# Transposed-score mask as a POOL select on the exponentials, head norm by Newton rounds on POOL, batch loop unrolled

## Chip, cores and metric

One core of one Trainium2 chip runs the kernel. The metric is the device time of one execution in microseconds (us). Times are compared between runs of both kernels on the same chip.

The engines are named as the profile names them: PE (TensorE matmul), PEld (its weight loads), DVE (VectorE), ACT (ScalarE), POOL (GpSimd), SP (SyncE, which issues DMAs). Each has its own queue and works it off in order; semaphores join them.

## What is computed

The input is x, of shape (4, 512, 512): 4 batches of 512 tokens. After a layernorm comes causal self-attention with 16 heads of 32, then a residual, a second layernorm, and a linear layer whose operands are rounded to fp8 and back in blocks of 128, then a second residual. The parts that the change touches:

```
def rmsnorm(x, w):                       # per head, over its 32 elements
    var = mean(square(x), axis=-1)
    return (x * rsqrt(var + 1e-6)) * w

q, k = rope(rmsnorm(q, q_gamma)), rope(rmsnorm(k, k_gamma))
mask   = q_idx >= k_idx                  # causal
scores = where(mask, q @ k.T / sqrt(32), -1e30)
out    = softmax(scores) @ v
```

## The kernel before

**Tiling.** Work goes in 16 steps, s = 4b + hg: four batches b, and in each four head groups hg of four heads (128 columns of q, k and v). 512 tokens are four tiles t of 128. The fp32 products are made of high and low fp32r parts.

**One step on PE** (`body` of the tensor block) has two halves. The first interleaves the projection for step s+2 (`project`, lines 386 to 388) with the untransposed scores of step s (`scores`, lines 413 and 418), from which DVE takes row maxima (`row_max`). At its fifth place stand the transposes of the rotated q and k of step s+1 (`transpose_qk`, line 399). Behind it, `attend(s - 1, ...)` finishes the previous step: probabilities times v (pv) and probabilities times ones (dn), line 462, for units 4 to 9.
The second half makes the transposed scores in ten units v = 0 to 9 (`t_scores`). A unit fills one of two PSUM banks `tp`: first a bf16 matmul of the identity with `mask_k` (line 437), which writes 0 or -1e30 into the diagonal blocks (one block for units 0 to 3, two for units 4 to 9), then the key-query matmuls (line 442) on top. ACT turns the bank into `prob[:, v, :]` by Exp (line 634), which frees it for unit v+2. Between the pairs of units stands other work (`slot_work`): out projection of the batch before at hg 0 and 1, transposes of the next batch's h at hg 1, and the fp8 linear layer of the batch before at hg 2 and 3. Behind unit 5 comes the pv product of units 0 to 3, which starts when four exponentials of the step are done (`attend` waits on `s_exp`) and, by `s_att`, when DVE has taken the previous step's result; the dn product of units 0 to 3 ends the step.

**One step on POOL** (`body` of the gpsimd block), in this order: at hg 0 `ln_power(b + 1)`; at hg 2 `ffn_power(b - 1)` (the reciprocal root for the second layernorm of the batch before); at hg 2 and 3 `round_fp8` twice; `cos_part(s + 2)`, which waits for the copy of the projected q and k; at hg 0 of batches 1 to 3 `att_lo(s - 1)`, which waits for ACT's high part; `sin_part(s + 2)`; `head_norm(s + 2)`; and at hg 1 to 3 `att_lo(s - 1)`. `head_norm` raises the 128x32 mean squares to the power -0.5 in one instruction (`power`, line 1011) and multiplies q and k by the result (line 1031). PE needs it for the transposes of the next step.

**DVE** keeps an order of its own: row maxima, with the fp8 quantisation (`ffn_quant`) woven in at hg 2 and 3, the sums of squares, `normalise(s - 1)`, sums of the linear layers. At hg 2, `ffn_shift(b - 1)` stands right behind the first row maximum and waits for `ffn_power`.

**Loop.** `batches` writes out batch 0 and batch 3, and runs batches 1 and 2 as a hardware loop over b on every engine.

Of the kernel before, what the change touches and what calls it, by code (L numbers as in the profile page):

```python
# [7 lines left out]
ALU = mybir.AluOpType  # L8
# [4 lines left out]
BF16 = mybir.dt.bfloat16  # L13
I32 = mybir.dt.int32

P = 128
B, N, D = 4, 512, 512
HD = 32
HALF = HD // 2
HG = P // HD  # L20
G = D // P
TT = N // P
QKV_G = 3 * P
SPLIT_ROWS = 3 * HD
SHIFT_ROW = SPLIT_ROWS
LN_EPS = 1e-5
RMS_EPS = 1e-6
THETA = 10000.0
NEG = -1e30
FP8_MAX = 448.0  # L30
FP8_MIN_NORMAL = 2.0 ** -6


ROUND_4BIT = 1.5 * 2.0 ** 20
EXPONENT_BITS = 0x7F800000
SM_SCALE = 1.0 / float(np.sqrt(HD))
# [6 lines left out]
ST_UNITS = ([[(j, 0, 0)] for j in range(HG)]  # L43
            + [[(j, 1, 0), (j, 3, N - P)] for j in range(HG)]
            + [[(j, 2, 0), (j + 1, 2, N // 2)] for j in (0, 2)])
NST = len(ST_UNITS)
# [29 lines left out]
def build_program(nc, x, w_qkv, w_out, q_gamma, k_gamma, w_ffn, rope, out):  # L76
    with ExitStack() as ctx:
        def sb(name, shape, dt=F32):
            return ctx.enter_context(nc.sbuf_tensor(name, shape, dt))
# [4 lines left out]
        def sem(name):  # L84
            return ctx.enter_context(nc.semaphore(name))
# [9 lines left out]
        ident = sb("ident", [P, P])  # L95
        ident_bf = sb("ident_bf", [P, P], BF16)
        mask_q = sb("mask_q", [P, P], BF16)
        mask_k = sb("mask_k", [P, P], BF16)
        ones = sb("ones", [P, HD])
        wait_v = sb("wait_v", [P, 1])  # L100
        half_neg = sb("half_neg", [P, 2 * HG * TT])
# [13 lines left out]
        v = sb("v", [P, G, TT, P])  # L115
        rot = sb("rot", [P, TT, 2 * P])
        tmp = sb("tmp", [P, TT, 2 * P])
        ss = sb("ss", [P, 2 * HG * TT])
        ssv = sb("ssv", [P, 2 * HG * TT])
        rs = sb("rs", [P, 2 * HG * TT])  # L120
        table = tmp[:, 0, 0:2 * TT * HD].rearrange("p (c t n) -> p c t n", c=2, t=TT)
        gamma = tmp[:, 1, 0:2 * HD].rearrange("p (i n) -> p i n", i=2)
        qkT_hi = sb("qkT_hi", [P, 2, N], F32R)
# [2 lines left out]
        k_stack = sb("k_stack", [P, 2, HG, N], F32R)  # L126
# [62 lines left out]
        s_sq = sem("squares_ready")  # L189
        s_ss = sem("square_sums")  # L190
        s_ssv = sem("mean_squares")
        s_rrs = sem("head_rstd")
        s_cos = sem("cos_part")
        s_sin = sem("sin_part")
        s_rsum = sem("rotated")
# [14 lines left out]
        s_dr = sem("den_reciprocal")  # L210
        s_db = sem("den_broadcast")
        s_att = sem("att_ready")
        s_att_hi = sem("attT_hi_ready")
        s_att_lo = sem("attT_lo_ready")
        s_x1l = sem("residual_loaded")
# [24 lines left out]
        def f(ap):  # L240
            return ap.bitcast(F32)
# [11 lines left out]
        def batches(eng, body):  # L253

            body(0, True, False)
            with eng.Fori(1, B - 1) as b:
                body(b, False, False)
            body(B - 1, False, True)

        def sin_part(eng, s):  # L260

            raw = qk[:].rearrange("p t (i j n) -> p t i j n", i=2, j=HG)
            t4 = tmp[:].rearrange("p t (i j n) -> p t i j n", i=2, j=HG)
            eng.wait_ge(s_ss, s + 1)
            for i in range(2):
                for h in range(2):
                    src = raw[:, :, i, :, (1 - h) * HALF:(2 - h) * HALF]
                    sin = rope_s[:, i, :, h * HALF:(h + 1) * HALF].unsqueeze(2).to_broadcast([P, TT, HG, HALF])
                    eng.tensor_tensor(t4[:, :, i, :, h * HALF:(h + 1) * HALF], src, sin, ALU.mult).then_inc(s_sin, 1)
# [60 lines left out]
        def _(pe):  # L330
# [96 lines left out]
            def t_scores(s, hg, v, more1):  # L427
                if v == 0:
                    pe.wait_ge(s_m, 16 * (s + 1))
                if v < 2 and more1:  # L430
                    pe.wait_ge(s_qk_lo, 2 * (s + 1) + v + 1)
                else:
                    pe.wait_ge(s_exp, NST * s + v - 1)
                bank = tp[v % 2]
                q_st, k_st = q_stack[0:SHIFT_ROW + 1, hg % 2], k_stack[0:SHIFT_ROW + 1, hg % 2]
                n, step = len(ST_UNITS[v]), max(1, ST_UNITS[v][-1][2] // P)
                pe.matmul(bank[:].rearrange("p (a n) -> p a n", n=P)[:, 0:(n - 1) * step + 1:step, :],  # L437
                          ident_bf[:], mask_k[:].unsqueeze(1).to_broadcast([P, n, P]), start=True, stop=False,
                          skip_group_check=True)
                for j, kt, lo in ST_UNITS[v]:  # L440
                    width = N - kt * P
                    mm = pe.matmul(bank[:, lo:lo + width], k_st[:, j, kt * P:(kt + 1) * P],  # L442
                                   q_st[:, j, kt * P:N], start=False, stop=True,
                                   skip_group_check=True)
                mm.then_inc(s_T, 1)

            def attend(s, hg, units, need, first_chunk, last_chunk, sums=(False, True)):

                pe.wait_ge(s_exp, NST * s + need)
                if first_chunk and not (isinstance(s, int) and s == 0):  # L450
                    pe.wait_ge(s_att, s)
                by_kt = {}
                for u in units:
                    for j, kt, lo in ST_UNITS[u]:
                        by_kt.setdefault(kt, []).append((u, j, lo))
                for sum_only in sums:
                    dst = dn if sum_only else pv
                    for n, (kt, parts) in enumerate(by_kt.items()):
                        for u, j, lo in parts:
                            c = slice(j * HD, (j + 1) * HD)  # L460
                            lhs = ones[:] if sum_only else v[:, hg, kt, j * HD:(j + 1) * HD]
                            mm = pe.matmul(dst[c, kt * P:N], lhs, prob[:, u, lo:lo + N - kt * P],  # L462
                                           start=(kt == 0), stop=(last_chunk and n == len(by_kt) - 1),
                                           skip_group_check=True)
                if True in sums:
                    mm.then_inc(s_pv, 1)
# [280 lines left out]
        def _(dve):  # L747
# [23 lines left out]
            def square_sums(s):  # L771
                dve.wait_ge(s_sq, s + 1)
                dve.tensor_reduce(ss[:], tmp[:].rearrange("p t (h n) -> p (t h) n", n=HD), AX.X, ALU.add).then_inc(s_ss, 1)
                dve.wait_ge(s_ss, s + 1)
                dve.tensor_scalar(ssv[:], ss[:], 1.0 / HD, RMS_EPS, ALU.mult, ALU.add).then_inc(s_ssv, 1)  # L775

            def rotated(s):
                dve.wait_ge(s_sin, 4 * (s + 1))
# [230 lines left out]
        def _(pool):  # L1009
            def power(dst, src, done):  # L1010
                pool.tensor_tensor(dst, src, half_neg[:, 0:src.shape[-1]], ALU.pow).then_inc(done, 1)  # L1011
# [11 lines left out]
            def head_norm(s):  # L1023
                pool.wait_ge(s_ssv, s + 1)
                if not (isinstance(s, int) and s == 0):
                    pool.wait_ge(s_rope, s)
                power(rs[:], ssv[:], s_rrs)
                pool.wait_ge(s_rsum, s + 1)
                pool.wait_ge(s_rrs, s + 1)
                r = rot[:].rearrange("p t (h n) -> p (t h) n", n=HD)  # L1030
                pool.tensor_tensor(r, r, rs[:].unsqueeze(2).to_broadcast([P, 2 * HG * TT, HD]), ALU.mult).then_inc(s_rope, 1)

# [18 lines left out]
            def ffn_power(p):  # L1051
                pool.wait_ge(s_fst, 9 * (p + 1))
                power(f_rs[:], f_var[:], s_frs)

            def body(b, first, last):
                for hg in range(G):
                    s = 4 * b + hg
                    if hg == 0 and not last:
                        ln_power(b + 1)
                    if hg == 2 and not first:  # L1060
                        ffn_power(b - 1)
                    t = 2 * (hg - 2)
                    if hg >= 2 and not first:
                        round_fp8(b - 1, t)
                        round_fp8(b - 1, t + 1)
                    if not (last and hg >= 2):
                        cos_part(s + 2)
                    if hg == 0 and not first:
                        att_lo(s - 1, (hg - 1) % G)
                    if not (last and hg >= 2):  # L1070
                        sin_part(pool, s + 2)
                    if not (last and hg >= 2):
                        head_norm(s + 2)
                    if hg > 0:
                        att_lo(s - 1, (hg - 1) % G)

            def step(ins, count=[0]):
                count[0] += 1
                ins.then_inc(s_pool_c, 1)
                pool.wait_ge(s_pool_c, count[0])  # L1080
# [8 lines left out]
            step(pool.memset(mask_q[:], 0.0))  # L1089
            step(pool.affine_select(mask_q[:], mask_q[:], pattern=[[-1, P]], compare_op=ALU.is_ge, fill=NEG,  # L1090
                                    base=0, channel_multiplier=1))
            step(pool.memset(mask_k[:], 0.0))
            step(pool.memset(f(k_stack[SHIFT_ROW:SHIFT_ROW + HD, :, :, :]), 1.0))
            pool.affine_select(mask_k[:], mask_k[:], pattern=[[1, P]], compare_op=ALU.is_ge, fill=NEG,
                               base=0, channel_multiplier=-1).then_inc(s_const, 1)
            pool.wait_ge(s_fold, 6)
            for g in range(2):
                cos_part(g)
# [25 lines left out]
```

## Time and profile before

| | us |
|---|---|
| median of 3 runs | 578.76 |
| lowest and highest run | 576.45, 582.31 |
| the profiled execution | 578.59 |
| its span, first to last instruction | 576.4 |
| PE busy | 490.5 |
| DVE busy | 390.1 |
| POOL busy | 273.0 |
| ACT busy | 214.6 |

The profiled execution took 578.59 us, of which 576.4 us lie between the first and the last instruction. The mean granted clock of PE over it was 0.93 of full speed. Step 1 begins at about 91 us, and step 15 ends at about 522 us, which leaves a start of 91 us and a tail of 54 us around the steady part. A busy share counts an engine's instructions wherever they lie; what the next section gives is the order in which single instructions wait for each other.

### The profile page before, as it was taken

Reading aid. Unit: us, or ns where it says so; the run is one execution under the profiler, and the core shown is the slowest. Engines: PE = TensorE matmul, PEld = TensorE weight load, DVE = VectorE, ACT = ScalarE, POOL = GpSimd, SP = SyncE. Lnnn points to the kernel's source line nnn. Section 1 sums busy time; section 2 is a strip of 40 time slices with the busy share of each in tenths; the row PEclk is TensorE's granted clock in tenths of the full one; section 3 lists DMA queues with packets and bytes.
Section 4 is the critical chain, followed back from the end, with each engine's and each line's share of the span. In section 5 each row is a group of like instructions: output and inputs, shape, how many; then the busy total and the mean of one; then the engine's idle time right before and its main releaser. Section 6 shows DMA issues by size and latency. Waiting matters only on the chain.

```text
span 576.4 us, 9354 instructions
## 1 busy us (share of the span) xinstructions
PE 490.5 (85%) x3248; PEld 344.6 (60%) x3248; DVE 390.1 (68%) x674; ACT 214.6 (37%) x446; POOL 273.0 (47%) x189
## 2 busy tenths in 40 slices
PE   2773959999998999999898999999999968789245
PEld 2763737685765777666575867575767634446133
DVE  4987595656657575878576576878646656763795
ACT  3440145645344326343324454444342333232200
POOL 3185072629363645484808182747454732211250
PEclk9997768999999999999999999999999997879757
DMA  8206132312353030303532121214331312102001
GB/s 295 80 6 175 40 75 96 89 48 66 79 192 97 5 97 11 89 24 93 179 121 51 47 64 41 71 35 132 115 88 31 81 37 75 38 19 92 0 0 73
DMA packets 30251, 43.90 MB, mean 76 GB/s; under 512 B 7296, under 2 KB 10752, under 8 KB 30208
## 3 DMA queue, kind: packets, MB, share of 16 engines
q1 hardware_dynamic: 28112, 40.04, 24.9%
q10 hardware_dynamic: 2096, 3.28, 1.6%
q8 instruction: 28, 0.46, 0.3%
q14 instruction: 15, 0.12, 0.1%
HBM read 13.80 MB, written 4.19 MB: 31 GB/s over the span
## 4 chain that ended last, share of the span: by engine, by line
PE 65%; DVE 17%; ACT 5%; issue 4%; DMA 3%; SPq 2%; POOL 2%; ACTq 0%; DVEq 0%; POOLq 0%
PE gp L386 7%; PE gp L388 6%; PE sp L418 6%; PE pv L462 6%; PE gp L387 6%; PE dn L462 6%; PE tp L442 5%; PE tp L437 3%; DVE rowmax L797 3%; ACT prob L634 2%; SPq L287 2%; PE sp L413 2%; PE tp L399 2%; DVE scl L824 2%; PE sp L500 2%
## 5 line engine op out<-in xcount | busy, mean ns | idle before, releaser
L797 DVE TENSOR_REDUCE rowmax<-sp 128x1 f32<-128x384 f32 (+3 forms) x176 | 112.4, 640 | 85.9 <-PE sp L418 85.5
L634 ACT ACTIVATE prob<-tp 128x512 f32<-128x512 f32 x160 | 87.9, 601 | 77.0 <-PE tp L442 74.5
L386 PE MATMUL gp<-wqkv_hi,hT_hi 128*128 128x384 f32 x256 | 93.1, 364 | 14.0 <-DVE wffn_lo L893 6.3
L418 PE MATMUL sp<-k_stack,q_stack 96*128 96x128 f32 (+3 forms) x256 | 88.8, 400 | 0.0
L388 PE MATMUL gp<-wqkv_hi,hT_lo 128*128 128x384 f32 x256 | 88.7, 347 | 0.0
L387 PE MATMUL gp<-wqkv_lo,hT_hi 128*128 128x384 f32 x256 | 88.6, 346 | 0.0
L1011 POOL TENSOR_TENSOR rs<-ssv,half_neg 128x32 f32<-128x32 f32 x16 | 87.7, 5478 | 0.6 <-DVE ssv L775 0.5
L1021 POOL TENSOR_TENSOR rot<-qk,rope_c 128x512 f32<-128x512 f32 x32 | 40.5, 1287 | 97.5 <-ACT qk L614 96.2
L442 PE MATMUL tp<-q_stack,k_stack 97*128 97x512 f32 (+3 forms) x256 | 74.3, 373 | 0.0
L614 ACT COPY qk<-gp 128x256 f32<-128x256 f32 x64 | 23.9, 374 | 124.7 <-PE gp L388 119.7
L386 PEld LDWEIGHTS gp<-wqkv_hi,hT_hi 128*128 128x128 f32 x256 | 50.8, 199 | 27.2 <-issue 19.0
L413 PE MATMUL sp<-mask_q,ident_bf 128*128 128x128 bf16 (+2 forms) x176 | 45.9, 261 | 13.3 <-DVE rowmax L797 6.6
L387 PEld LDWEIGHTS gp<-wqkv_lo,hT_hi 128*128 128x128 f32 x256 | 50.8, 198 | 2.5
L437 PE MATMUL tp<-mask_k,ident_bf 128*128 128x256 bf16 (+1 forms) x160 | 42.9, 268 | 11.0 <-ACT prob L634 8.0
L388 PEld LDWEIGHTS gp<-wqkv_hi,hT_lo 128*128 128x128 f32 x256 | 50.1, 196 | 0.0
L462 PE MATMUL pv<-prob,v 128*32 128x256 f32 (+3 forms) x512 | 46.8, 463 | 1.7 <-DVE att L814 1.7
L418 PEld LDWEIGHTS sp<-k_stack,q_stack 96*128 96x128 f32 x256 | 47.8, 208 | 0.7
L462 PE MATMUL dn<-prob,ones 128*32 128x256 f32 (+3 forms) x512 | 46.9, 464 | 0.0
L442 PEld LDWEIGHTS tp<-q_stack,k_stack 97*128 97x128 f32 x256 | 44.7, 205 | 0.2
L413 PEld LDWEIGHTS sp<-mask_q,ident_bf 128*128 128x128 bf16 x176 | 17.2, 98 | 45.4 <-issue 21.7
L1045 POOL TENSOR_TENSOR attT_lo<-att,attT_hi 128x512 fp32r<-128x512 f32 x16 | 20.5, 1281 | 45.9 <-ACT attT_hi L638 45.9
L437 PEld LDWEIGHTS tp<-mask_k,ident_bf 128*128 128x128 bf16 x160 | 15.7, 98 | 44.1 <-ACT prob L634 27.4
(156 smaller groups left out, 840.1 us busy)
## 6 DMA issues: line engine op xcount, KB each, us to landing
q_stack<-qkT_hi SPq DMA_DIRECT2D x128, 64.0 KB, 2.0
k_stack<-qkT_hi SPq DMA_DIRECT2D x128, 64.0 KB, 2.0
q_stack<-qkT_lo SPq DMA_DIRECT2D x64, 64.0 KB, 2.0
k_stack<-qkT_lo SPq DMA_DIRECT2D x64, 64.0 KB, 2.0
x<-in_L_attn_x SPq DMA_DIRECT2D x4, 1024.0 KB, 5.6
out<-x SPq DMA_DIRECT2D x16, 256.0 KB, 2.0
xh<-in_L_attn_x ACTq DMA_DIRECT2D x3, 1024.0 KB, 6.2
prob<-in_L_attn_w_qkv SPq DMA_DIRECT2D x3, 576.0 KB, 7.5
```

What stands on the lines that cost most here:

```text
L386: pe.matmul(dst, a_hi[:, i, :], w_hi[:, i], start=(i == 0), stop=False)
L387: pe.matmul(dst, a_hi[:, i, :], w_lo[:, i], start=False, stop=False)
L388: mm = pe.matmul(dst, a_lo[:, i, :], w_hi[:, i], start=False, stop=(i == G - 1))
L413: pe.matmul(bank[:, 0:n * width].rearrange("p (j n) -> p j n", n=width)[:, :, t * P:width], ident_bf[:], mask_q[:].unsqueeze(1).to_broadca ...
L418: mm = pe.matmul(bank[:, lo:lo + width], q_st[:, j, t * P:(t + 1) * P], k_st[:, j, 0:width], start=False, stop=True, skip_group_check=True)
L437: pe.matmul(bank[:].rearrange("p (a n) -> p a n", n=P)[:, 0:(n - 1) * step + 1:step, :], ident_bf[:], mask_k[:].unsqueeze(1).to_broadcast( ...
L442: mm = pe.matmul(bank[:, lo:lo + width], k_st[:, j, kt * P:(kt + 1) * P], q_st[:, j, kt * P:N], start=False, stop=True, skip_group_check=True)
L462: mm = pe.matmul(dst[c, kt * P:N], lhs, prob[:, u, lo:lo + N - kt * P], start=(kt == 0), stop=(last_chunk and n == len(by_kt) - 1), skip_g ...
L634: act.activation(prob[:, v, :], tp[v % 2][:], ACT.Exp, scale=SM_SCALE).then_inc(s_exp, 1)
L797: dve.tensor_reduce(m[:, heads[0]:heads[-1] + 1, t], src, AX.X, ALU.max).then_inc(s_max, 1)
L1011: pool.tensor_tensor(dst, src, half_neg[:, 0:src.shape[-1]], ALU.pow).then_inc(done, 1)
L1021: pool.tensor_tensor(r[:, :, i], raw[:, :, i], cos, ALU.mult).then_inc(s_cos, 1)
```

## The change

Three things are changed.

1. `mask_k` and its matmul (line 437) go. The key-query matmul starts the bank itself. In their place POOL zeroes the masked exponentials in SBUF, by one `affine_select` per unit (`zero_future`): 10 per step, 160 in all, on a 128x128 block for units 0 to 3 and on two such blocks for units 4 to 9. It waits for the exponential of its unit, and `attend` now waits for `s_causal`, which counts the selects, where it waited for `s_exp`.
2. The head norm's power instruction becomes 13 small POOL instructions on 128x32: a first guess by integer arithmetic on the bits, and three Newton rounds of four instructions, each waiting for the one before. `ss` is scaled by -0.5/32 on DVE for this, and that instruction takes over a wait on `s_rope`.
3. The loop over batches 1 and 2 is written out on every engine.

```diff
@@ batches
-            with eng.Fori(1, B - 1) as b:
+            for b in range(1, B - 1):
                 body(b, False, False)
@@ t_scores
-                n, step = len(ST_UNITS[v]), max(1, ST_UNITS[v][-1][2] // P)
-                pe.matmul(bank[:].rearrange("p (a n) -> p a n", n=P)[:, 0:(n - 1) * step + 1:step, :],
-                          ident_bf[:], mask_k[:].unsqueeze(1).to_broadcast([P, n, P]), start=True, stop=False,
-                          skip_group_check=True)
-                for j, kt, lo in ST_UNITS[v]:
+                for i, (j, kt, lo) in enumerate(ST_UNITS[v]):
                     width = N - kt * P
                     mm = pe.matmul(bank[:, lo:lo + width], k_st[:, j, kt * P:(kt + 1) * P],
-                                   q_st[:, j, kt * P:N], start=False, stop=True,
+                                   q_st[:, j, kt * P:N], start=(i == 0), stop=True,
@@ attend
-                pe.wait_ge(s_exp, NST * s + need)
+                pe.wait_ge(s_causal, NST * s + need)
@@ square_sums
+                if not (isinstance(s, int) and s == 0):
+                    dve.wait_ge(s_rope, s)
-                dve.tensor_scalar(ssv[:], ss[:], 1.0 / HD, RMS_EPS, ALU.mult, ALU.add).then_inc(s_ssv, 1)
+                dve.tensor_scalar(ssv[:], ss[:], -0.5 / HD, -0.5 * RMS_EPS, ALU.mult, ALU.add).then_inc(s_ssv, 1)
@@ head_norm
-                power(rs[:], ssv[:], s_rrs)
+                at = (1 + 4 * RSQRT_ROUNDS) * s - 1
+                pool.tensor_scalar(rs[:].bitcast(I32), ssv[:].bitcast(I32), -0.5, RSQRT_SEED,
+                                   ALU.mult, ALU.add).then_inc(s_nr, 1)
+                for r in range(RSQRT_ROUNDS):
+                    pool.wait_ge(s_nr, at + 4 * r + 2)
+                    pool.tensor_tensor(nr[:], rs[:], rs[:], ALU.mult).then_inc(s_nr, 1)
+                    pool.wait_ge(s_nr, at + 4 * r + 3)
+                    pool.tensor_tensor(nr[:], nr[:], ssv[:], ALU.mult).then_inc(s_nr, 1)
+                    pool.wait_ge(s_nr, at + 4 * r + 4)
+                    pool.tensor_scalar(nr[:], nr[:], 1.5, None, ALU.add).then_inc(s_nr, 1)
+                    pool.wait_ge(s_nr, at + 4 * r + 5)
+                    pool.tensor_tensor(rs[:], rs[:], nr[:], ALU.mult).then_inc(s_nr, 1)
                 pool.wait_ge(s_rsum, s + 1)
-                pool.wait_ge(s_rrs, s + 1)
+                pool.wait_ge(s_nr, at + 2 + 4 * RSQRT_ROUNDS)
@@ new in the gpsimd block
+            def zero_future(s, v):
+                pool.wait_ge(s_exp, NST * s + v + 1)
+                n, step = len(ST_UNITS[v]), max(1, ST_UNITS[v][-1][2] // P)
+                blocks = prob[:, v, :].rearrange("p (a n) -> p a n", n=P)[:, 0:(n - 1) * step + 1:step, :]
+                pool.affine_select(blocks, blocks, pattern=[[0, n], [1, P]], compare_op=ALU.is_ge, fill=0.0,
+                                   base=0, channel_multiplier=-1).then_inc(s_causal, 1)
@@ body of the gpsimd block
                     if not (last and hg >= 2):
                         sin_part(pool, s + 2)
+                    for v_ in range(4):
+                        zero_future(s, v_)
                     if not (last and hg >= 2):
                         head_norm(s + 2)
+                    for v_ in range(4, NST):
+                        zero_future(s, v_)
                     if hg > 0:
                         att_lo(s - 1, (hg - 1) % G)
```

The POOL queue in step 12 (batch 3, hg 0), which was written out before as well. `rot<-qk,rope_c` is `cos_part`, `tmp<-qk,rope_s` is `sin_part`, `rs` is the head norm's factor. Before:

```order
L1021 TENSOR_TENSOR rot<-qk,rope_c 128x4x128 [waits qk_transposed,qk_copied]
L1021 TENSOR_TENSOR rot<-qk,rope_c 128x4x128
L1045 TENSOR_TENSOR attT_lo<-att,attT_hi 128x512 [waits attT_hi_ready]
L269 TENSOR_TENSOR tmp<-qk,rope_s 128x4x4x16 [waits square_sums]
L269 TENSOR_TENSOR tmp<-qk,rope_s 128x4x4x16 x3
L1011 TENSOR_TENSOR rs<-ssv,half_neg 128x32 [waits qk_ready,mean_squares]
L1031 TENSOR_TENSOR rot<-rot,rs 128x1024 [waits head_rstd,rotated]
```

And in the changed kernel (the second and third Newton round left out of the rows, each four more rows like those from L1033 to L1039):

```order
L1022 TENSOR_TENSOR rot<-qk,rope_c 128x4x128 [waits qk_transposed,qk_copied]
L1022 TENSOR_TENSOR rot<-qk,rope_c 128x4x128
L1057 TENSOR_TENSOR attT_lo<-att,attT_hi 128x512 [waits attT_hi_ready]
L272 TENSOR_TENSOR tmp<-qk,rope_s 128x4x4x16 [waits square_sums]
L272 TENSOR_TENSOR tmp<-qk,rope_s 128x4x4x16 x3
L1071 AFFINE_SELECT prob<-prob 128x128 [waits exp_done] x4
L1029 TENSOR_SCALAR rs<-ssv 128x32 [waits qk_ready,mean_squares]
L1033 TENSOR_TENSOR nr<-rs 128x32 [waits rsqrt_step]
L1035 TENSOR_TENSOR nr<-nr,ssv 128x32 [waits rsqrt_step]
L1037 TENSOR_SCALAR nr<-nr 128x32 [waits rsqrt_step]
L1039 TENSOR_TENSOR rs<-rs,nr 128x32 [waits rsqrt_step]
```

The first four selects stand behind `cos_part`, `att_lo` and `sin_part`, and ahead of the head norm.

The end of step 13 and the beginning of step 14 on POOL (batch 3, hg 1 to hg 2) in the changed kernel, from the last Newton instruction on:

```order
L1039 TENSOR_TENSOR rs<-rs,nr 128x32 [waits rsqrt_step]
L1043 TENSOR_TENSOR rot<-rot,rs 128x1024 [waits rsqrt_step,rotated]
L1071 AFFINE_SELECT prob<-prob 128x2x128 [waits exp_done] x6
L1057 TENSOR_TENSOR attT_lo<-att,attT_hi 128x512 [waits attT_hi_ready]
L1012 TENSOR_TENSOR f_rs<-f_var,half_neg 128x4 [waits ffn_ln_step]
```

Before, `attT_lo` and `f_rs` followed the multiplication of `rot` directly; six selects have come between.

## Rows read from the trace of the kernel before

**Rows 1.** The page's busy times: us, share of the span, instructions.

```profile
PE 490.5 (85%) x3248; PEld 344.6 (60%) x3248; DVE 390.1 (68%) x674; ACT 214.6 (37%) x446; POOL 273.0 (47%) x189
```

**Rows 2.** The page's chain that ended last: shares of the span by engine.

```profile
PE 65%; DVE 17%; ACT 5%; issue 4%; DMA 3%; SPq 2%; POOL 2%; ACTq 0%; DVEq 0%; POOLq 0%
```

**Rows 3.** The page's groups: line engine op, count | busy, mean ns | idle before.

```profile
L437 PE MATMUL tp<-mask_k,ident_bf 128*128 128x256 bf16 (+1 forms) x160 | 42.9, 268 | 11.0 <-ACT prob L634 8.0
```

**Rows 4.** Timeline of PE, batch 1, hg 0: start, us, instruction [idle before].

```profile
180.44 0.23 PE L437 MATMUL tp<-mask_k,ident_bf 128*128 128x128 bf16 x1
180.80 0.23 PE L437 MATMUL tp<-mask_k,ident_bf 128*128 128x128 bf16 x1
...
184.79 1.07 PE L462 MATMUL pv<-prob,v 128*32 128x512 f32 x8 [0.85 <-DVE att L814]
...
187.12 0.39 PE L335 MATMUL gp<-wout_lo,attT_hi 128*128 128x512 f32 x1
187.35 0.39 PE L336 MATMUL gp<-wout_hi,attT_lo 128*128 128x512 f32 x1
```

**Rows 5.** Timeline of POOL: steps 4 and 7.

```profile
185.37 1.28 POOL L1045 TENSOR_TENSOR attT_lo<-att,attT_hi 128x512 fp32r<-128x512 f32 x1 [1.90 <-ACT attT_hi L638]
186.61 2.83 POOL L269 TENSOR_TENSOR tmp<-qk,rope_s 128x256 f32<-128x256 f32 x4
189.40 5.43 POOL L1011 TENSOR_TENSOR rs<-ssv,half_neg 128x32 f32<-128x32 f32 x1
194.97 1.92 POOL L1031 TENSOR_TENSOR rot<-rot,rs 128x1024 f32<-128x1024 f32 x1
...
277.86 5.47 POOL L1011 TENSOR_TENSOR rs<-ssv,half_neg 128x32 f32<-128x32 f32 x1
```

**Rows 6.** Timeline of PE: the pv product of step 7.

```profile
277.03 1.06 PE L462 MATMUL pv<-prob,v 128*32 128x512 f32 x8
```

**Rows 7.** Groups of POOL by shape: count | busy us, mean ns.

```profile
L1011 POOL TENSOR_TENSOR rs<-ssv,half_neg 128x32 f32<-128x32 f32 x16 | 87.7, 5478 | 0.6 <-DVE ssv L775 0.5
L1021 POOL TENSOR_TENSOR rot<-qk,rope_c 128x512 f32<-128x512 f32 x32 | 40.5, 1287 | 97.5 <-ACT qk L614 96.2 <-PE tp L399 1.3
L269 POOL TENSOR_TENSOR tmp<-qk,rope_s 128x256 f32<-128x256 f32 x56 | 40.3, 755 | 0.0
L1084 POOL TENSOR_SCALAR_AFFINE_SELECT ident<-ident 128x128 f32<-128x128 f32 x1 | 0.3, 294 | 0.2 <-POOL ident L1083 0.2
L1082 POOL MEMSET half_neg<- 128x32 f32 x1 | 0.1, 126 | 0.3 <-POOLq L1116 0.3
L1089 POOL MEMSET mask_q<- 128x128 bf16 x1 | 0.4, 416 | 0.1
```

**Rows 8.** Timelines of ACT and POOL, step 5 into step 6.

```profile
217.67 1.09 ACT L634 ACTIVATE prob<-tp 128x512 f32<-128x512 f32 x2 [2.35 <-PE tp L442]
...
225.12 1.28 POOL L1045 TENSOR_TENSOR attT_lo<-att,attT_hi 128x512 fp32r<-128x512 f32 x1 [3.25 <-ACT attT_hi L638]
226.36 1.00 POOL L1011 TENSOR_TENSOR f_rs<-f_var,half_neg 128x4 f32<-128x4 f32 x1
```

**Rows 9.** Timeline of DVE, beginning of step 6.

```profile
227.40 0.16 DVE L846 SCALAR_TENSOR_TENSOR f_nm<-f_mv,f_rs 128x4 f32<-128x4 f32 x1 [0.50 <-POOL f_rs L1011]
...
229.65 0.16 DVE L824 TENSOR_SCALAR scl<-amax 128x4 f32<-128x4 f32 x1
230.25 0.56 DVE L797 TENSOR_REDUCE rowmax<-sp 128x1 f32<-128x384 f32 x1 [0.44 <-PE sp L418]
...
236.75 1.12 DVE L824 TENSOR_SCALAR scl<-amax 128x4 f32<-128x4 f32 x1
```

**Rows 10.** Timeline of PE: where it resumes in step 0 and in step 8.

```profile
85.03 1.09 PE L508 MATMUL sp<-ident,v 128*128 128x128 f32 x4 [3.40 <-DVE v L886]
...
285.55 0.66 PE L386 MATMUL gp<-wqkv_hi,hT_hi 128*128 128x384 f32 x1 [2.31 <-issue]
```

**Rows 11.** Busy by stretch: us, PE, PEld, DVE, ACT, POOL (x), PEclk, DMA share, GB/s.

```profile
285.50:289.00 3.50, 3.45 (x12) 2.76 (x13) 0.69 (x1) 0.00 (x0) 1.12 (x1) 0.51 1.04 375
85.00:91.00 6.00, 5.95 (x25) 3.51 (x26) 2.50 (x4) 4.41 (x8) 5.63 (x2) 0.50 0.49 175
```

More of the change, by code:

```diff
@@ L31 @@
 FP8_MIN_NORMAL = 2.0 ** -6
+RSQRT_SEED = float(0x5F3759DF - 0x400000 - 0x40000000)
+RSQRT_ROUNDS = 3
 ROUND_4BIT = 1.5 * 2.0 ** 20
@@ L97, in build_program @@
         mask_q = sb("mask_q", [P, P], BF16)
-        mask_k = sb("mask_k", [P, P], BF16)
         ones = sb("ones", [P, HD])
@@ L120, in build_program @@
         rs = sb("rs", [P, 2 * HG * TT])
+        nr = sb("nr", [P, 2 * HG * TT])
         table = tmp[:, 0, 0:2 * TT * HD].rearrange("p (c t n) -> p c t n", c=2, t=TT)
@@ L191, in build_program @@
         s_ssv = sem("mean_squares")
-        s_rrs = sem("head_rstd")
         s_cos = sem("cos_part")
@@ L212, in build_program @@
         s_att = sem("att_ready")
+        s_causal = sem("future_keys_zeroed")
+        s_nr = sem("rsqrt_step")
         s_att_hi = sem("attT_hi_ready")
@@ L1091, in _ @@
                                     base=0, channel_multiplier=1))
[L1092 to L1095, printed above, removed]
+            pool.memset(f(k_stack[SHIFT_ROW:SHIFT_ROW + HD, :, :, :]), 1.0).then_inc(s_const, 1)
+            pool.wait_ge(s_const, 1)
             pool.wait_ge(s_fold, 6)
```

## The prediction, made before the changed kernel was run

> **What bounds the kernel.** I read the busy times first: PE has 490.5 of 576.4 us, POOL only 273.0, so POOL looks free [rows 1]. The chain of waits agrees: 65% of it is PE, 2% POOL [rows 2]. Then I left the shares and read PE's and POOL's timelines side by side around the one place where the change makes PE wait for POOL: the pv product of units 0 to 3. The question is when POOL's queue gets past `sin_part`, for the first four selects stand there. The start of the head norm's power instruction marks that moment in the trace of before. In step 4 (batch 1, hg 0) pv starts at 184.79 and the power at 189.40 [rows 4, 5]: POOL is 4.6 us late. In step 7 the two are at 277.03 and 277.86 [rows 5, 6]. So POOL, 47% busy, has no slack just where it is put on PE's path.
>
> **Price of a select.** A 128x128 fp32 select took 294 ns [rows 7]; it is the same shape as units 0 to 3. Four make 1.2 us, and a hand-over by semaphore about 0.15 us (the power of step 4 ends at 194.83, its user starts at 194.97 [rows 5]): 1.3 us. For two blocks the bounds are 0.29 us (length costs nothing) and 0.59 us (cost goes with length); I take 0.45, six of them 2.7 us.
>
> **Term 1, pv at hg 0 (steps 4, 8, 12).** `att_lo`, waiting for ACT, holds `sin_part` back there. Lateness 4.6, 4.6 and 4.5 us (step 4 is shown, the others repeat it) plus 1.3 each: **+17.6 us**. Everything behind pv in PE's queue waits too: units 6 and 7, the out projection, units 8 and 9, the next step. Nothing else was late at that place, so I let none of it be absorbed.
>
> **Term 2, pv in the other steps where POOL makes q and k (1, 2, 3, 6, 7, 10, 11).** Lateness is between -0.3 and +0.9 us, together 2.8 us, plus 7 x 1.3: **+11.9 us**. In steps 5, 9 and 13 the out projection delays pv, and in 14 and 15 POOL has no q and k to make: 0. In step 0 POOL is 2.5 us late, but PE stands idle for 3.40 us behind pv anyway [rows 10]: 0.
>
> **Term 3, the second layernorm's root at hg 2 (steps 6, 10, 14).** In step 5 the exponential of unit 3 ends at 218.8 [rows 8], 0.4 earlier without masks. POOL's four selects are then done at 218.9, not 214.4. Behind them: head norm, its multiplication 1.9 and 0.15, six selects 2.7, `att_lo` 1.3, `f_rs` 1.0. The 13 small instructions have no like in the trace. From two-input instructions of 512 and 256 elements (1287 and 755 ns) the line to 32 gives 0.29 us, nine of them 2.6; one-input ones lie between 0.13 (memset 128x32) and 0.42 (memset 128x128) [rows 7], I take 0.2 for four: 0.8; 13 hand-overs at 0.15: 1.9. Sum 5.3 us, hardly under the 5.5 of the power. Bounds: 13 x (0.13 + 0.15) = 3.6 and 13 x (0.42 + 0.15) = 7.4. So `f_rs` ends at 218.9 + 5.3 + 2.1 + 2.7 + 1.3 + 1.0 = 231.3 where it ended at 227.36 [rows 8]: 3.9 us late. Queued behind it on DVE is `f_nm` and then all of step 6's row maxima and quantisation [rows 9], on which PE's scores wait. DVE has little idle time in what follows (0.44 us once, less after that [rows 9]), so about 3 us reach PE. In step 14 the same sum comes out some 1.5 us longer, since step 13 has less PE work behind unit 3, but DVE has more gaps: I take 4. **+10 us** (bounds: 4.5 with the cheap head norm, 17 with the dear one). Masks saved in steps 5, 9 and 13 go into this wait and are not counted again.
>
> **Term 4, PE's clock.** After its 2.31 us of idleness PE ran at 0.51 of full speed, that is at 1.2 instead of 2.4 GHz, from 285.5 to 289.0 [rows 10, 11]: 0.49 x 3.5 = 1.7 us of work lost. After the 3.40 us up to 85.03 it ran at 0.50 until 91.0: 3.0 us lost. PE's waits of Term 1 will be 6 us long, so each costs between 1.7 and 3.0; I take 2: **+6 us**. The waits of Terms 2 and 3 are some 2 us long; I take 0 for them and keep 10 x 1.7 = 17 us for the range.
>
> **Gain 1, the masks.** Their busy time is 42.9 us [rows 3], but matmuls overlap. Two single-block units start 0.36 us apart (180.44 to 180.80); a matmul of 512 columns alone takes 0.23 (187.12 to 187.35) [rows 4]. So a mask costs PE 0.13 us, 160 of them 20.8 us at most. Those ahead of a pv that now waits for POOL are worth nothing. That leaves four per step in the ten steps of Terms 1 and 2 (5.2), all ten in steps 14 and 15 (2.6), and four in step 0 (0.5): **-8.3 us**.
>
> **Gain 2, the loop.** The idle 2.31 us, put down to issue, lies where the loop jumps back on PE, and it brings the slow clock of Term 4: 2.3 + 1.7 = **-4.0 us**. Entry and exit of the loop show no gap on PE.
>
> **Small ones.** In steps 6 and 10 PE waited about 0.8 us behind pv for DVE's sums, which are now done by then: -1.6. The first head norm lies on the start's path: -0.3. `ssv`'s new wait is on a head norm that ended a step earlier: 0. One fewer constant for `mask_k` hides behind the weights' loading: 0.
>
> **Sum.** 17.6 + 11.9 + 10 + 6 - 8.3 - 4.0 - 1.6 - 0.3 = +31.3 us, on the profiled execution's own 578.59 us: **610 us**. The median of the runs, 578.76, is the same to 0.2 us.
>
> **A rule weighed against the rows.** DVE's 128x4 `scl` took 0.16 us at 229.65 and 1.12 us at 236.75, when POOL was rounding to fp8 [rows 9]. The changed kernel keeps POOL busy some 5 us longer into steps 6, 7, 10, 11 and 14, 15, where DVE is what PE waits for. One such collision costs up to 1 us.
> The Trainium skill (GPSIMD Engine Reference, Specifications) says that POOL's SBUF interfaces are shared with VectorE, and that they contend with DVE instructions in a two-port mode or with two SBUF inputs. By that rule the sum would be some 6 us higher. My sum leaves it out, since the new instructions are short (0.3 us) where the one that held `scl` up was 1.3 us long.
>
> **Rivals.**
> - *The forecast*, 610 us, own range 600 to 621: 68%.
> - *POOL's new instructions are dear*: selects at 0.59 us. Ten steps x 4 x 0.3 = 12, and Term 3 gets 3 x 2 = 6: 628 us. Against it: the select's own row. 8%.
> - *POOL slows DVE*, the collision above in six steps at 1 us: 616 us. 8%.
> - *Only the direct waits*: `f_rs` turns out not to hold DVE up (POOL goes through the head norm fast) and the clock does not fall. 578.6 + 29.5 - 14.2 - 3 x 0.8 for the masks of steps 5, 9, 13 = 592 us. 8%.
> - *The waits are absorbed* outside hg 0, as later waits on DVE and ACT go, and the clock holds: 578.6 + 17.6 - 14.2 = 582 us. Against it: PE has hardly any waits left in those steps. 4%.
> - *Faster: a mask costs PE what its busy time says*, 0.27 us [rows 3], because its weight load and the fill of the array do not overlap. Then 42.9 us go instead of 8.3, if the waits for POOL do not eat them. With Terms 1 to 3 and no clock loss it is 578.6 + 39.5 - 5.9 - 42.9 = 569 us. It decides from about 0.25 us a mask on ((39.5 - 5.9 + 5.8) / 160). Against it: the spacing of 0.36 us for a whole unit, and that six of ten masks lie ahead of a wait for POOL. 4%.
>
> **Numbers.** The range reaches down to near the third rival and up to the dear POOL: 594 to 628 us. Within 1% means within 5.8 us, about what a measurement of this kernel can tell from no change. Faster by more: 4% (the last rival). Within 1%: 4% (the absorbed waits). Slower by more: 92%.
>
> **What the profile of the changed kernel would show.** Terms 1 and 2: among PE's waits, one of pv on POOL's select, three times some 6 us and seven times 1 to 2.2 us. Term 3: DVE's `f_nm` waits 3 to 4 us longer for `f_rs` than the 0.50 us of before, and PE's scores behind it. Term 4: the granted clock under 1.00 behind the three long waits. Gain 2: no issue gap at the change from batch 1 to batch 2. Prices: selects at 0.29 and 0.45 us, the chain of 13 at 5.3 us. The prediction is wrong if pv doesn't wait for POOL at hg 0, or if these waits are there and the steps are no longer for it.

## The result: 10.6% slower, twice the forecast loss

The changed kernel took 641.43 us (median of 4 runs, 641.18 to 641.63); the kernel before, run beside it, 580.07 us (576.45 to 582.31). The ratio is 1.106, with a 95% interval from 1.100 to 1.113. Slower was forecast, at 610 us with 594 to 628 as the range. The loss was forecast at 31 us and is 61. Ratios here and below, and the times of the third group of experiments, are of fast runs alone: the kernel before, which was slow there in 10 of 23 runs, had a median of 580.4 us with them and 577.4 without.

The page of the changed kernel, busy times and the chain that ended last (compare [rows 1, 2]):

```profile
PE 499.9 (78%) x3088; PEld 349.8 (55%) x3088; DVE 392.1 (61%) x674; ACT 213.8 (33%) x446; POOL 309.6 (48%) x539
...
PE 38%; POOL 30%; issue 19%; DVE 9%; ACT 3%; DMA 1%; ACTq 0%; POOLq 0%; DVEq 0%
```

PE has 160 instructions fewer and is busy 9 us longer; POOL's share has hardly moved (47 to 48%), but its part of the chain went from 2% to 30%. The mean granted clock fell from 0.931 to 0.872.

PE's longest waits, by what ended them:

```profile
PE pv L461 <- POOL prob L1071: 46.4, 11, 7.6
PE sp L416 <- DVE rowmax L798: 13.4, 16, 4.1
```

The first is the wait that the change made: 46.4 us in 11 waits, the longest 7.6. Three of them, in steps 0, 4 and 7 (start and length of pv; in brackets the wait before it and what ended it):

```profile
87.93 1.94 PE L461 MATMUL pv<-prob,v 128*32 128x512 f32 x8 [5.82 <-POOL prob L1071]
...
212.39 1.93 PE L461 MATMUL pv<-prob,v 128*32 128x512 f32 x8 [7.61 <-POOL prob L1071]
...
313.67 1.06 PE L461 MATMUL pv<-prob,v 128*32 128x512 f32 x8 [2.92 <-POOL prob L1071]
```

The second line, PE's scores behind DVE's row maxima, stood at 6.6 us in the kernel before; what it gained lies in the first halves of steps 6, 10 and 14, behind `f_rs`.

POOL's new instructions, by shape (count | busy us, mean ns):

```profile
L1071 POOL TENSOR_SCALAR_AFFINE_SELECT prob<-prob 128x256 f32<-128x256 f32 x96 | 36.0, 408 | 14.5 <-ACT prob L633 13.8
L1071 POOL TENSOR_SCALAR_AFFINE_SELECT prob<-prob 128x128 f32<-128x128 f32 x64 | 32.3, 529 | 18.3 <-ACT prob L633 18.3
```

The select of one block took 529 ns on average, longer than that of two blocks (408), where the only row of before had 294 [rows 7].

**Where the time went.** I cut each step on PE at three places: the transpose of the row maxima (end of the first half), the start of the pv product, and the end of the dn product that closes the step. In us, changed kernel minus kernel before, each difference from the timelines of the two traces, to about 0.1 us (step 8's first half also holds the gain of the written-out loop):

| step | first half | from there to pv | pv to the end |
|---|---|---|---|
| 1 | 0.4 | 1.8 | 0.0 |
| 2 | 0.0 | 4.1 | 2.4 |
| 3 | 0.6 | 2.2 | 2.4 |
| 4 | 2.9 | 6.6 | 0.8 |
| 5 | 0.0 | -0.8 | 0.0 |
| 6 | 1.9 | 2.9 | 1.4 |
| 7 | -0.1 | 2.9 | 1.4 |
| 8 | -3.9 | 6.6 | 1.0 |
| 9 | 0.0 | -0.8 | 0.0 |
| 10 | 2.7 | 2.5 | 1.3 |
| 11 | 0.0 | 2.9 | 1.4 |
| 12 | 0.0 | 6.5 | 1.5 |
| 13 | 0.0 | -0.5 | 0.0 |
| 14 | 4.4 | -0.2 | -0.2 |
| 15 | 0.1 | -0.1 | -0.2 |
| sum | 9.0 | 36.6 | 13.2 |

The start and step 0 are 4.4 us longer: 2.6 of it up to the row maxima of step 0, the rest in its second half, where pv waits 5.82 us for POOL. The tail is the same. Together this is 63 us, the difference of the two spans (639.3 and 576.4).

### The profile page after: what moved, and what is told of

The parts are those of the page before. It is cut to its first block, busy times and chain, and to the rows that moved or that the text cites. A ratio compares the mean times of both kernels' runs of the same rounds, so it can differ in the third digit from the quotient of the medians.

```text
span 639.3 us, 8730 instructions
## 1 busy us (share of the span) xinstructions
PE 499.9 (78%) x3088; PEld 349.8 (55%) x3088; DVE 392.1 (61%) x674; ACT 213.8 (33%) x446; POOL 309.6 (48%) x539
## 4 chain that ended last, share of the span: by engine, by line
PE 38%; POOL 30%; issue 19%; DVE 9%; ACT 3%; DMA 1%; ACTq 0%; POOLq 0%; DVEq 0%
POOL prob L1071 6%; POOL tmp L272 4%; POOL rot L1022 4%; PE gp L389 4%; PE pv L461 4%; PE gp L391 4%; PE gp L390 4%; PE sp L421 3%; PE dn L461 3%; PE tp L441 3%; POOL rot L1043 3%; POOL attT_lo L1057 2%; DVE rowmax L798 2%; POOL q L1053 2%; POOL rs L1039 2%
## 5 line engine op out<-in xcount | busy, mean ns | idle before, releaser
L421 PE MATMUL sp<-k_stack,q_stack 96*128 96x128 f32 (+3 forms) x256 | 90.4, 407 | 0.0
L461 PE MATMUL pv<-prob,v 128*32 128x256 f32 (+3 forms) x512 | 53.6, 519 | 46.4 <-POOL prob L1071 46.4
L1071 POOL TENSOR_SCALAR_AFFINE_SELECT prob<-prob 128x256 f32<-128x256 f32 (+1 forms) x160 | 68.4, 456 | 32.8 <-ACT prob L633 32.1
L441 PE MATMUL tp<-q_stack,k_stack 97*128 97x512 f32 (+3 forms) x256 | 70.7, 376 | 14.0 <-ACT prob L633 10.7
L461 PE MATMUL dn<-prob,ones 128*32 128x256 f32 (+3 forms) x512 | 48.8, 480 | 0.0
L461 PEld LDWEIGHTS pv<-prob,v 128*32 128x32 f32 x512 | 14.1, 117 | 60.9 <-POOL prob L1071 48.8
L272 POOL TENSOR_TENSOR tmp<-qk,rope_s 128x256 f32<-128x256 f32 x56 | 40.1, 750 | 0.0
L772 DVE TENSOR_REDUCE ss<-tmp 128x32 f32<-128x1024 f32 x16 | 19.5, 1219 | 26.3 <-ACT tmp L620 26.2
```

The source lines that it names most:

```text
L421: mm = pe.matmul(bank[:, lo:lo + width], q_st[:, j, t * P:(t + 1) * P], k_st[:, j, 0:width], start=False, stop=True, skip_group_check=True)
L1071: pool.affine_select(blocks, blocks, pattern=[[0, n], [1, P]], compare_op=ALU.is_ge, fill=0.0, base=0, channel_multiplier=-1).then_inc(s_c ...
```

## The experiments

All times are medians; "before" is the kernel before, run beside each group of four on the same chip: 578.2, 580.6 and 577.4 us for the three groups. Every kernel called "the changed kernel with ..." stands against 641.4 us.

### 1. The three parts of the change, one at a time

**The loop alone.** `for b in range(1, B - 1)` in the kernel before.

> The kernel before with only the batch loop written out. Theory: the jump back cost PE 2.3 us of idleness and 1.7 us of slow clock, nothing else changes: 576 us, 4 us under before. Rival: the stall moves elsewhere (other engines' fetches), 580 us, no change.

Measured 574.3 us against 578.2, ratio 0.993 (0.990 to 0.996). The theory holds: 3.9 us less. PE at the change from batch 1 to batch 2, where 2.31 us of issue stood [rows 10], now:

```profile
281.15 1.07 PE L462 MATMUL dn<-prob,ones 128*32 128x512 f32 x8
282.15 0.44 PE L386 MATMUL gp<-wqkv_hi,hT_hi 128*128 128x384 f32 x1
```

No gap, and step 8's first half is 3.9 us shorter. No other kernel of the study that computes the whole attention is as fast.

**Mask by select, power instruction kept.**

```diff
-                pool.tensor_scalar(rs[:].bitcast(I32), ssv[:].bitcast(I32), -0.5, RSQRT_SEED, ...
-                for r in range(RSQRT_ROUNDS):
...
+                power(rs[:], ssv[:], s_rrs)
```

> The changed kernel with the head norm back to one power instruction (mask by POOL select, loop written out). Theory: the waits of pv for the selects are nearly the whole loss; the power instruction takes about 1 us longer than the 13 small ones in the steady steps, so 641 to 646 us. Rival: the 13 small instructions are a large part of the loss, then 600 us or less.

Measured 644.8 us: the mask change alone carries the whole loss. The Newton rounds save 3.4 us within the changed kernel, which has the written-out loop as well.

**Newton rounds without the selects.** The same edit the other way round, on the kernel with the loop written out.

> The kernel before with the loop written out and the three Newton rounds, masks as before. Theory: POOL's head norm has slack of about 1 us or more in the steady steps, and at the start the 13 small instructions take 7.0 us where the power took 5.6: 576 to 579 us, at most 2 us from the loop alone. Rival: the small instructions collide with DVE in the steady part: over 585 us.

Measured 575.5 us (ratio to before 0.995, 0.992 to 0.998), beside 574.3 for the loop alone, 1.2 us more, as the theory had it. The 13 instructions are harmless where nothing waits for them, and worth nothing.

**No mask at all.** Neither mask matmul nor select; future keys are left in the sums.

```diff
-                pe.matmul(bank[...], ident_bf[:], mask_k[...], start=True, ...)
+                for i, (j, kt, lo) in enumerate(ST_UNITS[v]):
...
+                                   ..., start=(i == 0), stop=True,
```

> The kernel before with the loop written out and the transposed scores not masked at all: neither mask matmul nor select. It shows what the masks cost on PE. Theory: 0.13 us each, at most 20.8 us, less where ACT's exponentials or DVE set the pace: 558 to 564 us. Rival: they cost their busy time of 0.27 us each: 540 us or less. Other rival: the exponentials set the pace anyway: 572 us or more.

Measured 570.0 us (ratio 0.983, 0.977 to 0.989): dropping all 160 mask matmuls at no cost gives 4.4 us on the 574.3 of the loop, not 10 to 16. The second rival (the exponentials set the pace) comes nearer. By the cuts of the table, most steps got only 0.1 to 0.3 us shorter, steps 5 and 9 0.6, and only steps 14 and 15 more, 1.6 and 0.9: PE's wait for the exponentials grew from 7.8 to 11.0 us. And part was given back by the clock: step 1's first half took 14.9 us instead of 13.2, at a clock of 0.88 instead of 0.99, and step 8 from pv to its end 11.8 us where the loop alone took 10.2. The stretches of step 8, in that order (us, PE, PEld, DVE, ACT, POOL, PEclk, DMA share, GB/s):

```profile
302.20:314.10 11.90, 11.77 (x49) 7.72 (x49) 4.08 (x6) 3.94 (x8) 11.05 (x7) 0.73 0.09 22
```

```profile
303.30:313.50 10.20, 10.20 (x54) 6.17 (x53) 4.03 (x5) 3.46 (x8) 9.90 (x7) 0.90 0.05 13
```

So about 570 us is all that a free mask on another engine could have reached in this program.

### 2. The wait of pv

**Selects ahead of `att_lo` and `sin_part`.**

```diff
                         cos_part(s + 2)
+                    for v_ in range(4):
+                        zero_future(s, v_)
                     if hg == 0 and not first:
                         att_lo(s - 1, (hg - 1) % G)
                     if not (last and hg >= 2):
                         sin_part(pool, s + 2)
-                    for v_ in range(4):
-                        zero_future(s, v_)
```

> The changed kernel with POOL's selects for units 0 to 3 moved ahead of att_lo (hg 0) and sin_part, right behind cos_part; all the same work. Theory: pv is late because cos_part, att_lo and sin_part stand ahead of the selects. Then pv starts within about 1 us of its place in the kernel before and the slow clock behind it goes too; what is left of the loss is the late root at hg 2 and the start: 590 to 600 us, 41 to 51 us under the changed kernel. Rival: the selects themselves are too slow or collide with DVE wherever they stand: over 615 us. A late head norm could take some back, since sin_part comes 1 to 2 us later.

Measured 613.4 us (ratio 1.056, 1.049 to 1.062). 28 us came back, fewer than the 41 to 51 of the theory, but the rival's "over 615" is not met either. The wait of pv for POOL is gone from PE's list, and the single-block selects took 306 ns on average. What took its place:

```profile
PE tp L402 <- POOL rot L1043: 8.8, 4, 3.7
PE sp L416 <- DVE rowmax L798: 8.8, 10, 3.2
PE sp L378 <- DVE x L870: 8.1, 4, 3.6
```

`sin_part` and with it the head norm and DVE's `rotated` come later. PE waits for the head norm in the next step (L402), and in steps 5 and 9 the sums behind `rotated` in DVE's queue (L870) hold up the transposes of h: those steps are 6.1 us longer behind pv. POOL's queue has two users with a deadline there, and each order makes one of them late.

**`att_lo` at hg 0 behind the selects.**

```diff
-                    if hg == 0 and not first:
-                        att_lo(s - 1, (hg - 1) % G)
                     if not (last and hg >= 2):
                         sin_part(pool, s + 2)
                     for v_ in range(4):
                         zero_future(s, v_)
+                    if hg == 0 and not first:
+                        att_lo(s - 1, (hg - 1) % G)
```

> The changed kernel with att_lo at hg 0 behind the first four selects instead of ahead of sin_part. Theory: sin_part at hg 0 then starts 3.2 us (batch 3: 4.4 us) earlier, pv in steps 4, 8 and 12 waits 2 to 3 us instead of 6.6, and its clock loss shrinks: 627 to 632 us. Rival: the exponentials or DVE hold pv back there anyway: 638 us or more.

Measured 631.4 us, in the range of the theory. From the row maxima to pv, steps 4, 8 and 12 are 3.2, 3.2 and 4.4 us shorter than in the changed kernel, as the waiting time of `att_lo` in the queue says. The clock's part did not shrink with it: behind pv these steps took 1.5 us more, 0.2 less and 0.6 more.

**Only the selects of units 4 to 9 on POOL**, which are used half a step later; units 0 to 3 masked on PE, loop written out, power instruction.

```diff
+                if v < 4:
                     pe.matmul(bank[...], ident_bf[:], mask_k[...], start=True, ...)
...
+                if need <= 4:
+                    pe.wait_ge(s_exp, NST * s + need)
+                else:
+                    pe.wait_ge(s_causal, (NST - 4) * s + need - 4)
```

> The kernel before with the loop written out, masks of units 0 to 3 by matmul as before, and only units 4 to 9, whose results are used a half step later, by POOL's selects behind the head norm (one power instruction). Theory: the waits of pv for the selects of units 0 to 3 are the loss; without them POOL's selects cost nothing and the 96 dropped masks give 1 to 4 us on the 574.3 us of the written-out loop: 571 to 574 us. Rival: the six selects make the head norm or f_rs late, or POOL and DVE collide: 580 us or more.

Measured 575.7 us (ratio 0.998, 0.994 to 1.002), 1.7 us over the theory's range and well under the rival's. PE has no wait for the 96 selects, with a mean of 407 ns. In the trace the steps lie between 0.4 us more and 1.4 us less than with the loop alone, but for steps 3 and 4 with 3.7 and 0.8 us more: in step 3 the transposed scores wait 0.95 us for a DMA, and behind it the clock is at 0.50. So a direct cost of the selects does not show, and of the 96 dropped masks little; by the two ratios the whole may still be some 3 us slower than the loop alone.

**The same with Newton rounds.**

> The same with the three Newton rounds for the power instruction. Theory: no step waits for the head norm, so the 1.1 us that it is shorter in the steady part are worth nothing, and the start is 1.5 us longer: 572 to 576 us. Rival: POOL is now on the path and the shorter head norm shows: 2 us or more under the version with the power instruction.

Measured 578.5 us (ratio 1.002, 0.998 to 1.006), 2.8 us over the version with the power instruction; that is neither the theory (572 to 576) nor the rival. It differs from the changed kernel in that PE masks units 0 to 3 and waits for no select there, and in that `mask_k` is made at the start again (1.4 us there, by the experiment on the start below): some 62 us hang on those 64 selects.

### 3. What a wait costs besides its length

**PE kept busy.**

```diff
+                if sums == (False,):
+                    for _ in range(FILL.get(s, 0)):      # 7 to 26
+                        pe.matmul(pv[:], k_stack[..., 0, 0:P], q_stack[..., 0, :], start=True, stop=True, ...)
                 pe.wait_ge(s_causal, NST * s + need)
```

> The changed kernel in which PE works off useless matmuls (7 to 26 of 512 columns, into the pv bank that is overwritten afterwards) while it would wait for the selects in steps 1 to 4, 6 to 8 and 10 to 12. Theory: the waits cost twice, once as waiting and once by the 1.2 GHz clock behind them; with PE kept busy the granted clock stays at 2.4 GHz and 12 to 18 us come back though PE has more work: 624 to 630 us. Rival: the clock is no part of the loss: 641 us, or more by what the useless matmuls run over the waits.

Measured 629.2 us (ratio 1.085, 1.080 to 1.091), in the range of the theory: 12.3 us less with 150 matmuls more (3238 instead of 3088). Step 4 from pv to its end in the changed kernel and in this one, and step 2:

```profile
212.40:222.80 10.40, 10.40 (x49) 6.77 (x50) 2.77 (x4) 2.38 (x5) 7.19 (x20) 0.84 0.00 0
146.70:153.30 6.60, 6.40 (x25) 2.52 (x25) 0.00 (x0) 2.78 (x5) 5.39 (x15) 0.50 0.01 2
```

```profile
208.20:217.00 8.80, 8.80 (x50) 5.98 (x49) 2.75 (x4) 2.25 (x5) 5.85 (x15) 1.00 0.01 2
146.00:151.00 5.00, 3.72 (x25) 1.51 (x25) 0.43 (x1) 2.48 (x5) 3.93 (x15) 1.00 0.00 0
```

PE's clock (the third number from the end) was 0.84 and 0.50 behind the waits, and is 1.00 with the filling. Two more such stretches of the changed kernel, behind the pv of step 3 (wait 2.12 us) and of step 7 (2.92 us):

```profile
175.60:182.10 6.50, 6.35 (x25) 2.47 (x25) 0.00 (x0) 2.78 (x5) 5.34 (x15) 0.50 0.48 174
313.60:321.20 7.60, 7.13 (x33) 4.19 (x33) 3.00 (x4) 2.48 (x5) 6.38 (x19) 0.78 0.09 35
```

Nearly everything of the column "pv to the end" is the clock: with filling it is 0.0 in steps 2 and 3, -0.2 in steps 6, 7, 10 and 11, and -0.8 or -0.6 at hg 0. The filling was a little too long at hg 0 and in step 3 (pv 1.8 to 2.6 us later behind the row maxima than in the changed kernel), so 12.3 us is a lower bound for what the clock took.

### 4. The late root, the collisions, the start

**`f_rs` ahead of the six selects.**

```diff
+                    if hg == 1 and not first:
+                        ffn_power(b - 1)
                     for v_ in range(4, NST):
                         zero_future(s, v_)
```

> The changed kernel with f_rs (the second layernorm's root) ahead of the six selects of step hg 1, instead of behind them and att_lo. Theory: it is released 3 to 4 us earlier, and steps 6, 10 and 14, whose first halves were 1.9, 2.7 and 4.4 us longer than before, get that back, with some clock: 629 to 634 us. Rival: those steps are late by the slow clock and by collisions of POOL and DVE: 641 us.

Measured 637.4 us, 4.0 us less, short of both. DVE's wait in front of `f_nm` in step 6 was this in the changed kernel (0.50 us in [rows 9]):

```profile
257.94 0.16 DVE L847 SCALAR_TENSOR_TENSOR f_nm<-f_mv,f_rs 128x4 f32<-128x4 f32 x1 [3.31 <-POOL f_rs L1012]
```

and is gone here (`scl`, a little behind it, takes 0.96 us now where [rows 9] had 0.16, the collision with POOL that the prediction weighs):

```profile
255.66 0.35 DVE L847 SCALAR_TENSOR_TENSOR f_nm<-f_mv,f_rs 128x4 f32<-128x4 f32 x1
258.09 0.96 DVE L825 TENSOR_SCALAR scl<-amax 128x4 f32<-128x4 f32 x1
```

The first halves of steps 6, 10 and 14 are 2.0, 2.8 and 2.7 us shorter than in the changed kernel, 7.5 us. The rest of the program gave 3.5 back, for the most part behind pv: step 4 took 1.6 us longer there, step 10 1.2, step 11 1.0 and step 7 0.8, at clocks of 0.72, 0.66, 0.67 and 0.70 where the changed kernel had 0.84, 0.79, 0.78 and 0.78. Step 4 lies ahead of the first `f_rs` that was moved, so at least there the slower clock is no effect of the new order. The mean clock is 0.863 against 0.872.

**DVE's addition after the selects.**

```diff
                     if more2:
+                        dve.wait_ge(s_causal, NST * s + 4)
                         rotated(s + 2)
```

> The changed kernel in which DVE's addition of the rotated parts (1.2 us, two SBUF inputs) waits for the first four selects. Theory: both are released by the end of sin_part and the selects are held up by it; apart, a select takes 0.29 us instead of 0.53, pv is released 0.8 us earlier in ten steps: 630 to 634 us. Rival: a select on the exponentials costs 0.5 us by itself: 641 us, no change, or slower if DVE's work comes late.

Measured 634.4 us (ratio 1.091, 1.084 to 1.098), 7.0 us less, 0.4 over the theory's range. Its cause holds: from the row maxima to pv, nine steps are 1.0 us shorter and step 2 3.0. In the changed kernel, step 2, the four selects and what DVE did beside them, from the timelines of POOL and DVE (start and length in us; in brackets the wait before it and what ended it):

```profile
142.63 4.06 POOL L1071 TENSOR_SCALAR_AFFINE_SELECT prob<-prob 128x128 f32<-128x128 f32 x4
...
142.71 1.29 DVE L781 TENSOR_TENSOR rot<-rot,tmp 128x1024 f32<-128x1024 f32 x1 [0.38 <-POOL tmp L272]
143.92 2.37 DVE L938 TENSOR_TENSOR wout_lo<-x,wout_hi 128x2048 fp32r<-128x2048 f32 x1
```

With DVE's addition behind them:

```profile
141.39 1.05 POOL L1072 TENSOR_SCALAR_AFFINE_SELECT prob<-prob 128x128 f32<-128x128 f32 x4
...
142.53 1.25 POOL L1030 TENSOR_SCALAR rs<-ssv 128x32 int32<-128x32 int32 x1
143.86 2.15 POOL L1034 TENSOR_TENSOR nr<-rs 128x32 f32<-128x32 f32 x1
...
142.48 1.23 DVE L781 TENSOR_TENSOR rot<-rot,tmp 128x1024 f32<-128x1024 f32 x1 [1.38 <-POOL prob L1072]
143.62 2.30 DVE L939 TENSOR_TENSOR wout_lo<-x,wout_hi 128x2048 fp32r<-128x2048 f32 x1
```

Four selects take 1.05 us instead of 4.06. The collision moves to the head norm's first two instructions, which take 1.25 and 2.15 us instead of 0.22 and 0.24, just as long as DVE's two. DVE's own two take no longer. POOL's small instruction waits until DVE's with two SBUF inputs is over.
The Trainium skill (GPSIMD Engine Reference, Specifications) names this contention, with DVE instructions that have two SBUF inputs; the rows agree.

The later addition has a price of its own: the sums behind it in DVE's queue come later, PE waits for them in steps 5 and 9 (0.81 and 0.69 us in step 5), and these steps are 1.7 us longer behind pv.

**The start.**

```diff
+            pool.wait_ge(s_hT, TT)
             pool.memset(f(k_stack[SHIFT_ROW:SHIFT_ROW + HD, :, :, :]), 1.0).then_inc(s_const, 1)
```

> The changed kernel in which POOL's 3.7 us memset of k_stack waits until the four tiles of h are transposed. Theory: without the memset of mask_k ahead of it, it runs into DVE's first layernorm (5.19 us instead of 1.91) and the start is late by it; apart, 1.5 to 3 us come back: 638 to 640 us. Rival: the late start is hidden by the weights: 641 us.

Measured 641.0 us: no difference to be told. Step 1 does start 1.4 us earlier (93.8 instead of 95.2), so the late start is not hidden by the weights, though the time is the rival's; steps 1 to 4 give 1.1 of it back. That the memset held up DVE is in the changed kernel's rows:

```profile
10.32 5.19 DVE L958 TENSOR_SCALAR xh<-xh,ln_mv,ln_rs 128x512 f32<-128x512 f32 x4 [1.14 <-POOL ln_rs L1012]
...
11.53 3.70 POOL L1115 MEMSET k_stack<- 32x4096 f32 x1
```

The four layernorm instructions took 1.91 us in the kernel before, where `mask_k`'s memset stood ahead of the long one and delayed it to 12.25 us.

## Why the prediction was wrong, step by step

The sign, the place and the mechanism were right: pv waits for POOL's selects, most of all at hg 0. The size was off by half, and these are the terms that failed.

| term | forecast | measured |
|---|---|---|
| 1, pv at hg 0 | +17.6 | +19.7 |
| 2, pv in seven more steps | +11.9 | +19.3 |
| 3, `f_rs` | +10 | +9.0 in the three first halves |
| 4, clock | +6 | at least 12.3 |
| gain 1, masks | -8.3 | -4.4 at best, all 160 gone |
| gain 2, loop | -4.0 | -3.9 |
| step 0 and start | -0.3 | +4.4 |
| DVE's sums in steps 6 and 10 | -1.6 | 0 |

- **Price of a select** ("Four make 1.2 us"). The row of before was of a select with nothing beside it. In the steady steps four took 2.0 us, in step 2 4.06, since the event that releases them, the end of `sin_part`, also releases DVE's `rotated`. That is 0.8 us in nine steps and 2.9 in step 2: 10 us of the miss, of which the experiment got 7.0 back. I had weighed the shared interface in one direction only, POOL slowing DVE, and called the new instructions too short to matter. It is the short ones that get hurt: one of the four in the nine steady steps took 1.27 us instead of 0.29, and in step 2 two took 1.27 and 2.33, where DVE's two took 1.29 and 2.37.
- **Term 4** ("I take 0 for them"). The clock fell behind the waits of Term 2 as well, of 2.1 to 2.9 us and one of 4.15, in six steps of seven (0.50 in steps 2 and 3, 0.78 or 0.79 in 6, 7, 10 and 11; not in step 1, with 1.60 us). I had one gap of 2.31 us with a slow stretch behind it [rows 10, 11] and kept the 17 us for the range, when that row spoke for taking them. In steps 2 and 3 they cost 2.4 us each behind pv, and step 3's went on into step 4 (2.9 us).
- **Gain 1.** The price of 0.13 us on PE was right as a bound. But in the second half of a step PE waits for a bank that ACT frees, so a shorter unit mostly waits longer (7.8 us of such waits with the masks, 11.0 without). Together with the slow clock behind such waits, 4.4 us were left.
- **Term 3** was right in size and cause in the first halves; the wait in front of `f_nm` grew from 0.50 to 3.31 us. Moving it back gained only 4.0 us on the whole.
- **Head norm.** 5.3 us were forecast for the chain of 13; in step 1 it ran from 117.63 to 122.08, 4.45 us. The prices were nearly right, 0.24 to 0.25 us for a two-input instruction instead of 0.29 and 0.22 to 0.29 for the others instead of 0.2; the hand-overs had been taken too dear, at 0.15 us where they took 0.08 or 0.09. At the start, beside DVE's work, it took 7.0 us (33.87 to 40.87) against 5.7 for the power, which turned the forecast -0.3 into a loss.
- **"One fewer constant hides"** was wrong: it moved a 3.7 us memset into DVE's first layernorm, 1.4 us by the experiment.
- **Step 0** ("2.5 us late, but PE stands idle": 0). pv waited 5.82 us for POOL and the 3.40 us of idleness behind it went, yet from the row maxima to its end the step is 1.9 us longer.
- **DVE's sums in steps 6 and 10** (-1.6). The trace of before has no wait of PE for them behind pv: steps 6 and 10 take 6.2 us from pv to their end, as steps 7 and 11 do. Waits of 0.85 us for DVE stand in front of pv in steps 4 and 8, [rows 4], and are in Term 1's starting point already.

Among the rivals, "POOL's new instructions are dear" came nearest in mechanism, at 8%, though for another reason than its own. What no case had was several of them at once: dearer selects, and a slow clock behind nearly every wait. The 4.4 us at the start can be divided by where step 0 ends, at 95.24 us in the changed kernel: with the memset moved it is 93.82, with the power instruction 93.94, so that 1.4 is the memset's and 1.3 the head norm's, and the rest lies mostly in step 0's wait for POOL. The total doesn't show it: giving the memset's part back changed it by less than its noise. What stays open is why the slow stretches of the clock are longer in one kernel than in another behind waits of the same length, and with it why 3.5 us of the gain by the earlier `f_rs` were lost.

## What to carry to other kernels

A busy share of 47% says nothing about slack (POOL's was 47%, and PE then waited 46.4 us for it): before work is put on a quiet engine, find where its queue stands when the result is needed, and price a wait of the bottleneck twice, once for its length and once for the clock behind it. Work that is used half a step later can be moved there at little or no cost, but look first at what the bottleneck would do with the time: here 160 matmuls less were worth 4.4 us of 574. And a short instruction on POOL should not be released by the event that also releases a long two-input instruction on DVE.

## What was not expected of the hardware

- A select of 0.29 us on POOL took up to 2.33 us beside a DVE subtraction of 2048 elements with two SBUF inputs (2.37 us).
- The other way round, one POOL memset of 3.70 us stretched four DVE instructions from 1.91 to 5.19 us together.
- A chain of 13 dependent POOL instructions on 128x32 took 4.45 us, 0.34 us each with the hand-over, less than one power instruction on the same 128x32 (5.43 us).
- Useless matmuls in a wait made the kernel 12.3 us faster, since in the stretches behind it PE's granted clock was 1.00 (2.4 GHz), where without them it was 0.50 (1.2 GHz) in step 2 and 0.84 in step 4.
